# Four preparations moved in a fused transformer-and-recurrence kernel: one block for setup and attention, W_emb by pieces, W_hh split in the middle slots, W_ih loaded by pieces, the last three pairs written out

## The diff under test

The setup and the attention become one block. The setup's tiles lie in tiles that the attention uses later. In the new order each engine starts with an opening sequence, then runs slots 0 to 31, then a closing sequence written out for pairs 28 to 31 (`N3` to `N0`). W_emb comes in four pieces, each with its semaphore, and the embedding's matmuls go piece by piece. The coupling is turned and split in slot 0, W_out in slots 0 and 1 with its low part on VectorE. W_hh comes in twelve pieces of 128x512, one in each of the slots 4 to 15, rounded by ScalarE straight from float32 with the scale, and with its low part on VectorE. W_ih comes in three groups of four such pieces, loaded in slots 28, 30 and 31 and split in slot 31 and in the closing sequence. The last pair's softmax takes its exponentials in one instruction, after a subtraction and before a sum on VectorE, and its shifted copy `x1` has a place of its own.

```diff
+        def load_whh(k):
+            if k < 4:
+                sp.wait_ge(cp_lo, KC)
                 sp.wait_ge(wo_lo, 1)
+            need(sp, whh_lo, k - 3)
+            sp.dma_start(stage[k % 4], W_hh[k // 3 * PART:(k // 3 + 1) * PART, k % 3 * D:(k % 3 + 1) * D]).then_inc(whh_in[k % 4], 16)
+
+        def load_wih(g):
+            if g == 0:
+                sp.wait_ge(whh_lo, WHH_PIECES)
+            elif g == 1:
+                sp.wait_ge(xy_T, NP)
             else:
+                sp.wait_ge(xn_ready, NP)
                 sp.wait_ge(ssq_done, NP * 2)
+                sp.wait_ge(qkv_done, (NP - 1) * 3)
+            for c in range(KC):
+                sp.dma_start(wih32[g][c], W_ih[c * PART:(c + 1) * PART, g * D:(g + 1) * D]).then_inc(wih_in[g], 16)
...
+            if 0 <= i + 2 - WHH_FROM < WHH_PIECES:
+                load_whh(i + 2 - WHH_FROM)
+            if i == NP - 4:
+                load_wih(0)
+            if i == NP - 2:
+                load_wih(1)
             if p := pair(-2):
                 load_rows(p, 1)
+            if i == NP - 1:
+                load_wih(2)
+
+        sp.dma_start(condtok, cond).then_inc(cond_in, 16)
+        for c in range(KC):
+            sp.dma_start(we32[c], W_emb[c * PART:(c + 1) * PART, :]).then_inc(wemb_in[c], 16)
+        for p in FIRST2:
+            load_x(p)
+        for c in range(KC):
+            sp.dma_start(wq32[:, c, :], W_qkv[c * PART:(c + 1) * PART, :]).then_inc(wqkv_in[c], 16)
+        sp.dma_start(cp32, coupling.rearrange("(c p) n -> p c n", p=PART)).then_inc(cp_in, 16)
+        sp.dma_start(wo32, W_out.rearrange("(c p) n -> p c n", p=PART)).then_inc(wo_in, 16)
+        sp.wait_ge(rows_ready, 1)
+        sp.dma_start(rows_dram, i0h).then_inc(rows_out, 16)
+        load_x(THIRD)
+        sp.wait_ge(rows_out, 16)
         run(sp, slot)
+        load_rows(N1, 0)
+        move_x1(N2)
+        load_rows(N1, 1)
+        load_rows(N0, 0)
+        move_x1(N1)
+        load_rows(N0, 1)
+        move_x1(N0)
...
     @block.gpsimd
...
+        shift_x(FIRST2[0])
+        low_x(FIRST2[0])
         run(pool, slot)
+        low_x1(N2)
+        add_taps(N3, 0)
+        add_taps(N3, 1)
+        pool.wait_ge(qk_T, NP)
+        nc.gpsimd.memset(x1_last[:, 1, :, KC - 1, :, :], 0.0).then_inc(last_blank, 1)
+        norm_p(N0)
+        add_taps(N2, 0)
+        add_taps(N2, 1)
+        low_x1(N1)
+        low_x1(N0)
+        for p in (N1, N0):
+            add_taps(p, 0)
+            add_taps(p, 1)
...
+        def high_whh(k):
+            act.wait_ge(whh_in[k % 4], 16 * (k // 4 + 1))
+            a(whh_piece(k, 0), stage[k % 4], scale=WS).then_inc(whh_hi, 1)
+
+        def high_wih(g, c):
+            act.wait_ge(wih_in[g], 16 * KC)
+            act.wait_ge(qkv_done, (NP - 1) * 3 + g + 1)
+            a(wih_piece(g, c, 0), wih32[g][c], scale=WS).then_inc(wih_hi, 1)
...
+        def exps_at_once(p):
+            act.wait_ge(sub_done, 1)
+            a(S[:, :, :], S[:, :, :], ACT.Exp, scale=-1.0).then_inc(exp_done, 1)
...
+            if 0 <= i - WHH_FROM < WHH_PIECES:
+                high_whh(i - WHH_FROM)
+            if i == NP - 1:
                 for c in range(KC):
+                    high_wih(0, c)
+
+        act.wait_ge(cond_T, 1)
+        a(condT[:, :, :], psC).then_inc(cond_kept, 1)
+        for p in FIRST2:
+            squares_x(p)
+            guess(p.n, X)
+        high_wq(0)
+        high_wq(1)
+        keep_xT(FIRST2[0])
+        high_wq(2)
+        high_wq(3)
+        high_x(FIRST2[0])
         run(act, slot)
+        high_x1(N2)
+        high_qk(N0, 0)
+        high_qk(N0, 1)
+        high_wih(1, 0)
+        high_wih(1, 1)
+        high_p(N1, 0)
+        high_p(N1, 1)
+        exps_at_once(N0)
...
     @block.vector
...
+        grid()
+        for p in FIRST2:
+            means(X, None, p)
+            newton(p.n, X)
+            scale_x(p)
+        weights_of_taps()
+        low_wq(0)
+        low_wq(1)
+        modulation()
+        modulate(FIRST2[0])
+        low_wq(2)
+        low_wq(3)
+        gains_and_seeds()
         run(dve, slot)
+        build(N2, 0, range(KC))
+        low_qk(N0, 0)
+        low_qk(N0, 1)
+        build(N2, 1, range(KC))
+        least(N0)
+        subtract_least(N0)
+        low_p(N1, 0)
+        low_p(N1, 1)
+        sum_p(N0)
+        invert_sum(N0)
+        low_o(N1)
+        weigh_taps(N2, 0)
+        weigh_taps(N2, 1)
+        for c in range(KC):
+            low_wih(0, c)
+        build(N1, 0, range(KC))
+        residual(N1)
+        build(N1, 1, range(KC))
+        low_p(N0, 0)
+        low_p(N0, 1)
+        for c in range(KC):
+            low_wih(1, c)
+        low_o(N0)
+        for c in range(KC):
+            low_wih(2, c)
+        residual(N0)
+        weigh_taps(N1, 0)
+        build(N0, 0, range(KC))
+        weigh_taps(N1, 1)
+        build(N0, 1, range(KC))
+        weigh_taps(N0, 0)
+        weigh_taps(N0, 1)
...
     @block.tensor
...
+        embed(0)
+        embed(1)
+        pe.wait_ge(w1_ready, 1)
+        for c in range(KC):
+            last = nc.tensor.transpose(psW[:, c, :], w1[:, c * PART:(c + 1) * PART], ident[0:B, 0:B])
+        last.then_inc(w1_T, 1)
+        embed(2)
+        turn_x(FIRST2[0])
+        embed(3).then_inc(emb_done, 1)
+        turn_x(FIRST2[1])
         run(pe, slot)
+        turn_qk(N0)
+        scores(N0)
+        turn_p(N1)
+        sample(N2, 0)
+        sample(N2, 1)
+        mix(N1, 0)
+        mix(N1, 1)
+        proj(N1)
+        turn_p(N0)
+        mix(N0, 0)
+        mix(N0, 1)
+        proj(N0)
+        for p in (N1, N0):
+            sample(p, 0)
+            sample(p, 1)
```

More of the change, by code:

```diff
@@ L87, in program @@
             biasT=sb("biasT", [PART, KC]), biasF=sb("biasF", [PART, KC, B]), alphas=sb("alphas", [PART, 1]), pshift=sb("pshift", [PART, 1]))
[L88 to L99, removed]
+        with ExitStack() as s:
+            attention_and_sampling(nc, s, XR, condT, ident, Wx, later, x, cond, W_emb, b_emb, g_norm, W_qkv, g_q, g_k, W_out, W_ih, W_hh,
+                                   b_ih, b_hh, coupling, bias, rows_dram)
@@ L100, in program @@
         with ExitStack() as s:
             recurrences(nc, s, XR, condT, later, out)
[L104 to L226, removed]
-        dve.wait_ge(small_in, 16 * (5 + 2 * (PART // DH)))
-        v.tensor_tensor(brz[:, :], bihT[:, 0:2 * KC], bhhT[:, 0:2 * KC], ALU.add).then_inc(brz_done, 1)
-        v.tensor_scalar(seedN[:, 0, :, :], bhhT[:, 2 * KC:3 * KC].unsqueeze(2).broadcast_to([PART, KC, B]), WS, None, ALU.mult)
-        v.tensor_scalar(seedN[:, 1, :, :], bihT[:, 2 * KC:3 * KC].unsqueeze(2).broadcast_to([PART, KC, B]), WS, None, ALU.mult)
-        v.tensor_scalar(later["biasF"][:, :, :], biasT[:, :].unsqueeze(2).broadcast_to([PART, KC, B]), 1.0, None, ALU.mult)
-        dve.wait_ge(brz_done, 1)
-        v.tensor_scalar(seedRZ[:, :, :, :].rearrange("p g c b -> p (g c) b"), brz[:, :].unsqueeze(2).broadcast_to([PART, 2 * KC, B]),
-                        WS, None, ALU.mult)
-        v.tensor_scalar(gqk[:, :], gq[:, 0:1], gq[:, 1:2], -float(DH) ** -0.5, ALU.mult, ALU.mult)
-        dve.wait_ge(emb_done, 1)
-        for c in range(KC):
-            v.tensor_scalar(modA[:, c, :], psE[:, c, :], bemb[:, c:c + 1], 1.0, ALU.add, ALU.add).then_inc(mod_step, 1)
-            v.tensor_scalar(modB[:, c, :], psE[:, KC + c, :], bemb[:, KC + c:KC + c + 1], None, ALU.add)
-        dve.wait_ge(mod_step, KC)
-        for c in range(KC):
-            v.tensor_scalar(modA[:, c, :], modA[:, c, :], gnorm[:, c:c + 1], None, ALU.mult)
-    @block.tensor
-    def _(pe):
-        pe.wait_ge(consts, 2)
-        pe.wait_ge(cond_in, 16)
-        for c in range(KC):
-            last = nc.tensor.transpose(psC[:, c, :], condtok[:, c * PART:(c + 1) * PART], ident[0:B, 0:B])
-        last.then_inc(cond_T, 1)
-        pe.wait_ge(w1_ready, 1)
-        for c in range(KC):
-            last = nc.tensor.transpose(psW[:, c, :], w1[:, c * PART:(c + 1) * PART], ident[0:B, 0:B])
-        last.then_inc(w1_T, 1)
-        pe.wait_ge(cond_kept, 1)
-        pe.wait_ge(wemb_in, 16)
-        for m in range(2 * KC):
-            for c in range(KC):
-                last = nc.tensor.matmul(psE[:, m, :], we32[:, c, m * PART:(m + 1) * PART], condT[:, c, :],
-                                        start=(c == 0), stop=(c == KC - 1))
-        last.then_inc(emb_done, 1)
@@ L266, in attention_and_sampling @@
-def attention_and_sampling(nc, ctx, XR, ident, keep, later, x, rows_dram, W_out, coupling, W_hh, W_ih):
+def attention_and_sampling(nc, ctx, XR, condT, ident, Wx, later, x, cond, W_emb, b_emb, g_norm, W_qkv, g_q, g_k, W_out, W_ih, W_hh,
+                           b_ih, b_hh, coupling, bias, rows_dram):
     B, T, D = x.shape
@@ L275, in attention_and_sampling @@
     NP = B // 2
+    N0, N1, N2, N3 = (Pair(NP - d, (NP - d) // 2, (NP - d) % 2) for d in (1, 2, 3, 4))
+    FIRST2 = [Pair(n, 0, n) for n in range(2)]
+    THIRD = Pair(2, 1, 0)
```

(164 more changed lines are left out.)

225 lines of the change are left out of this document (129 added, 96 removed).

## The program it belongs to

```python
x = x + attention(x, cond, ...)      # 16 heads of 32, 64 tokens, modulated RMS norm, o + o @ W_out
x = x + sample(x, cond)              # 1-D grid sampling along D, grid = cond: w0*x[i0] + w1*x[i0+1]
x = x + gru(cond, x, W_ih, W_hh)     # scan over the 64 tokens, h0 = cond
x = x + oscillator(cond, cond, x, coupling, bias)  # scan over 64 steps, four RK4 stages each
# x (64, 64, 512) f32; cond (64, 512); W_emb (512, 1024); W_qkv, W_ih, W_hh (512, 1536);
# W_out, coupling (512, 512)
# modulation: scale, shift = split(cond @ W_emb + b_emb); xn = rms(x, g_norm) * (1 + scale) + shift
```

## Where the time went without the edit

| | |
|---|---|
| device time, median of 3 (lowest, highest) | 1648.12 us (1647.46, 1651.53) |
| profiled execution: its own time / its span | 1647.89 / 1646.1 us |
| mean granted TensorE clock | 0.978 |
| busy: PE, PEld, DVE, ACT, POOL | 94%, 84%, 82%, 58%, 42% |
| DMA | 53.60 MB, mean 33 GB/s |
| 0 to 130 us: PE busy in windows of 10 us | 1.1, 8.9, 5.2, 3.6, 10.0, 5.5, 6.3, 7.2, 9.6, 6.1, 6.4, 9.9, 9.9 |
| 130 to 600 us: PE busy | 99% to 100% |
| 650 to 740 us: PE busy in windows of 10 us | 0.3, 5.2, 3.7, 7.1, 5.4, 5.0, 6.5, 5.8, 9.7 |

### Its profile

The page is one execution under the profiler, slowest core; times in us unless marked ns, Lnnn a source line. Parts: engine busy times, 40 slices in busy tenths (PEclk is TensorE's granted clock), DMA queues, the critical chain, the costliest instruction groups (busy, mean ns, idle before and its releaser), DMA issues.

```text
span 1646.1 us, 96481 instructions
## 1 busy us (share of the span) xinstructions
PE 1541.6 (94%) x42458; PEld 1379.9 (84%) x42458; DVE 1343.4 (82%) x3314; ACT 956.4 (58%) x2947; POOL 696.3 (42%) x833
## 2 busy tenths in 40 slices
PE   4789999999999997569999999999999999999995
PEld 4457777777777775469999999999999999999994
DVE  4478888888888886338999999999999999998897
ACT  3766676666676665425555555555555555555553
POOL 2445444455444454344433444444434444433442
PEclk9999999999999999679999999999999999999999
DMA  6301111111111111200000000000000000000001
GB/s 203 103 28 42 49 42 44 41 47 44 48 41 44 41 35 56 76 8 8 15 15 15 14 15 14 14 15 14 14 14 13 13 14 14 15 14 14 15 14 15
DMA packets 97076, 53.60 MB, mean 33 GB/s; under 512 B 77040, under 2 KB 85360, under 8 KB 96656
## 3 DMA queue, kind: packets, MB, share of 16 engines
q1 hardware_dynamic: 96208, 47.41, 11.3%
q0 software_dynamic: 448, 0.02, 0.1%
HBM read 30.56 MB, written 8.45 MB: 24 GB/s over the span
## 4 chain that ended last, share of the span: by engine, by line
PE 54%; DVE 1%; issue 1%; POOL 0%; ACT 0%; POOLq 0%; ACTq 0%; DVEq 0%
PE ps_RZ L1027 22%; PE ps_F L1054 14%; PE ps_N L1027 11%; PE ps_F L1059 7%; DVE ps_S L1194 0%; DVE rest L1194 0%; DVE ts L1219 0%; DVE cub L1223 0%; ACT ps_T L1091 0%; POOL en L1332 0%; DVE ps_E L1194 0%; DVE qst L1194 0%; DVE Qs L1318 0%; DVE Hf L1215 0%; DVE P L1311 0%
## 5 line engine op out<-in xcount | busy, mean ns | idle before, releaser
L1054 PE MATMUL ps_F<-ts,Cp 128*128 128x64 f16 x8192 | 281.2, 193 | 11.7 <-ACT ts L1091 11.5
L1054 PEld LDWEIGHTS ps_F<-ts,Cp 128*128 128x128 f16 x8192 | 256.6, 98 | 12.7 <-ACT ts L1091 12.4
L829 PE MATMUL psQ<-Wx,front 128*128 128x512 f16 x1152 | 265.4, 381 | 0.0
L1091 ACT ACTIVATE ts<-qst 128x256 f16<-128x256 f32 x192 | 80.1, 417 | 313.3 <-DVE qst L1194 313.3
L829 PEld LDWEIGHTS psQ<-Wx,front 128*128 128x128 f16 x1152 | 110.6, 98 | 116.9 <-issue 1.6
L1027 PE MATMUL ps_RZ<-xs,Wx 128*128 128x64 f16 x6144 | 201.5, 193 | 2.4 <-POOL xs L1336 2.4
L1027 PE MATMUL ps_RZ<-hs,Whh 128*128 128x64 f16 x6144 | 200.2, 193 | 0.6 <-POOL hs L1332 0.4
L1027 PEld LDWEIGHTS ps_RZ<-xs,Wx 128*128 128x128 f16 x6144 | 189.4, 98 | 3.5 <-POOL xs L1336 3.3
L1027 PEld LDWEIGHTS ps_RZ<-hs,Whh 128*128 128x128 f16 x6144 | 188.0, 98 | 0.9 <-POOL hs L1332 0.6
L1332 POOL TENSOR_TENSOR en<-rz,dn 128x256 f32<-128x256 f32 x64 | 46.8, 731 | 283.0 <-issue 271.7
L1059 PE MATMUL ps_F<-ts,Cp 128*128 128x64 f16 x4096 | 161.5, 193 | 0.1
(11 more groups left out here) (168 smaller groups left out, 3402.2 us busy)
## 6 DMA issues: line engine op xcount, KB each, us to landing
front<-in_x SPq DMA_DIRECT2D x32, 256.0 KB, 2.6
rows<-rows_dram SPq DMA_DIRECT2D x64, 128.0 KB, 2.9
out<-ot SPq DMA_DIRECT2D x512, 16.0 KB, 1.8
x<-x SPq DMA_DIRECT2D x32, 224.0 KB
XR<-in_L_cond_W_qkv SPq DMA_DIRECT2D x4, 768.0 KB, 15.2
room<-in_L_cond_W_hh SPq DMA_DIRECT2D x4, 768.0 KB, 4.3
front<-in_L_cond_W_ih SPq DMA_DIRECT2D x4, 768.0 KB, 7.2
XR<-in_L_cond_W_emb SPq DMA_DIRECT2D x1, 2048.0 KB, 9.8
```

The costliest lines, as they stand in the source:

```text
L829: last = mm(psQ[:, n, :], xn[p.u][:, i, c, :], Wqkv[:, j, c, n * D:(n + 1) * D], start=(c == 0 and t == 0), stop=(c == KC - 1 and t == 2))
L1054: mm(psF[:, s % 2, m, :], Cp[:, i, c, m * PART:(m + 1) * PART], ts_[:, 0, c, :], start=(c == 0 and m == 0 and i == 0), stop=False, skip_gr ...
L1091: return nc.scalar.activation(out, in_, f, **k)
```

## Measured

The edit saved 2.4% of the run time.

| | before | after |
|---|---|---|
| device time, median of 4 (lowest, highest) | 1648.01 us (1647.46, 1651.53) | 1608.6 us (1607.33, 1609.89) |
| profiled execution: its own time / its span | 1647.89 / 1646.1 | 1609.89 / 1608.1 |
| mean granted TensorE clock | 0.978 | 0.984 |
| busy PE, DVE, ACT, POOL | 94%, 82%, 58%, 42% | 96%, 84%, 58%, 42% |

The ratio is 0.9756 with a 95% interval of 0.9739 to 0.9774: 39.4 us faster.

A forecast was written before the change was run, and what follows sets the result against it. TensorE was taken to bound the middle, latency the start, and VectorE to be the busy engine at the end. Terms: -16 - 14 - 22 + 1 = -51, from 1648 to 1597 us, range 1584 to 1612.

The forecast's parts named there:

- Start of the attention: Path to the first projection at 43.00 us: W_emb by pieces starts the embedding about 6 us earlier; 16 us saved.
- Slots 0 to 3: First four slots, 77.6 us, full of W_hh and W_out splitting ahead of the attention's own work: 14 us saved.
- Closing: Stretch from 649.23 to 721.5 us, 72 us holding about 35 of TensorE work: 22 us saved.
- Middle slots 4 to 31: TensorE sets the pace at 18.88 us a slot; W_hh pieces in twelve slots add only 1 us.
- four full slots less three samplings: Estimate for slots 0 to 3: four full slots less three samplings of 3.9 us each are 63.8 us.
- This allowance: Mixing and output projection that early slots lack, unsized, left for waits and for coupling work moved into slot 0.
- modulation by about 23 us, its shift and split by 27: Opening, before the first projection: modulation expected by about 23 us, its shift and split by 27; 16 us saved.
- the only way to end slower: W_hh pieces and new W_ih order hold TensorE over 1.9 us a slot in 28 slots: 1650 us; slower 0.02.
- The three places: Where the change acts: the middle +1 us, the start -16 us with slots 0 to 3 -14 us, the end -22 us.
- the 14.55 us wait: Closing of the old kernel: the first sampling waited 14.55 us behind three W_ih loads.
- the closing's forecast of 50 us: Closing after the change: last taps near 45 us; with slower-clocked matmuls and handoffs, 50 us taken.
- the causes that I named for the old closing: Sampling waits of 14.55 us behind W_ih loads and 7.45 for a shift; ScalarE held by W_ih and per-head exponentials.

## Afterwards

### Why the prediction was right in its direction and too large by three tenths

The kernel became 39.4 us faster, where 51 were forecast, at 1608.6 us inside the range of 1584 to 1612.

**Main cause.** The change took waits off TensorE in three stretches: 21.0 us in the closing (from the end of slot 31 to the first matmul of the recurrences), 13.7 before the first projection and 8.1 in slots 0 to 3. It paid 3.3 of them back in the middle slots. The two largest pieces that a run isolates are W_hh's preparation gone from slots 0 to 3, 13.4 us there less the 3.3 in the middle, and W_ih's loads no longer ahead of a shift in the transfer queue, 9 to 12 us.

- Start of the attention, forecast 16 us, measured 13.7: the first projection moved from 43.00 to 29.28 us. With all of W_emb awaited before the first embedding matmul it moved back to 36.08, so the pieces are worth 6.8 us; the other 6.9 go with the block boundary gone and the first tile normalised beside the embedding, which were not run apart.
- Slots 0 to 3, forecast 14 us, measured 8.1. Moving W_hh alone out of them in the old kernel took them from 77.6 to 64.2 us, 13.4 less. The coupling and W_out, prepared inside these slots in the changed kernel, and a slower first projection took 5.3 of that back.
- Closing, forecast 22 us, measured 21.0. In the old kernel, leaving W_ih out (neither loaded nor split) took the closing from 72.6 to 61.0 us, and only issuing its three first loads behind the shift of pair 29's copy took it to 62.9. With its code unchanged this stretch took 69.9 in another profile, so W_ih is worth 9 to 12 us. Its cost was a shift of 0.26 MB that queued behind 2.3 MB of a weight whose first matmul came 60 us after the sampling that waited. Computing pair 31's scores ahead of pair 29's sampling brought 2.2 us more, too little to be told from the scatter. The last pair's own tile is worth 2.0 us in the stretch where it acts, by the chain of one trace, and the short softmax, all of pair 31's exponentials in one instruction, nothing that shows (52.1 us without it, 51.6 with it). The rest, some 5 us, goes with the order written out on ScalarE, VectorE and GpSimd; no run isolates it.
- Middle slots 4 to 31, forecast +1 us, measured +3.3.

**What failed, by its size.**

*Slots 0 to 3: four full slots less three samplings are 63.8 us, and the missing mixing and projection is left for waits and for the coupling.* This allowance was used twice. With W_hh moved alone the four slots took 64.2 us: the waits of the filling pipeline already used all of it. The changed kernel also prepares the coupling and W_out there, and the four took 69.5. Slot 0 took 15.1 us against 11.6. Of this, 2.7 us are the first projection, whose first 12 matmuls, after 3.16 us of waiting, took 5.3 us where 12 later ones take 2.75; and 1.9 us are the coupling's transpositions on TensorE, in part offset by shorter waits and faster turns. Slot 1 took 17.4 us against 15.8, because its scores waited where they had not (ScalarE, then TensorE):

```profile
45.05 1.91 ACT L404 ACTIVATE Wo<-room 128x2048 f16<-128x2048 f32 x1 [2.79 <-DVE room L724]
...
47.69 0.65 ACT L404 ACTIVATE qkT<-psA,gqk 128x512 f16<-128x512 f32 x1
...
49.78 0.97 PE L932 MATMUL psB<-qkT 32*64 32x64 f16 x96 [1.78 <-DVE qkT L592]
```

ScalarE's rounding of W_out had waited for VectorE, which was busy with the coupling's low parts. So it came into slot 1, ahead of the rounding of query and key, and the scores waited 1.78 us. W_out's low part on VectorE, 3.29 us from 60.90, cost next to nothing: slot 2 took 17.4 us against 17.3.

*Start: modulation by about 23 us, its shift and split by 27.* Here the shift is the modulation's addition, and the split gives the tile's two float16 parts. They ended at 29.2. The chain was right, but GpSimd's two steps of it ran beside VectorE's splitting of W_qkv. VectorE and GpSimd in the kernel after:

```profile
23.94 4.27 DVE L702 SCALAR_TENSOR_TENSOR Wx<-Whh,Wx 128x1536 f16<-128x1536 f32 x2
24.11 2.48 POOL L362 TENSOR_TENSOR front<-front,modB 128x512 f32<-128x512 f32 x1 [13.29 <-DVE front L696]
...
27.34 1.88 POOL L368 TENSOR_TENSOR front<-front 128x512 f16<-128x512 f32 x1 [0.74 <-ACT front L404]
```

The shift took 2.48 us and the split 1.88, against 1.05 and 1.15 in the kernel before: 2.2 us, the whole of the miss. VectorE's two splits ran 23.94 to about 25.7, and then:

```profile
25.61 2.60 DVE L702 SCALAR_TENSOR_TENSOR Wx<-Whh,Wx 128x1536 f16<-128x1536 f32 x1
```

The page "SBUF — State Buffer" of the Trainium skill, section "Who interferes with whom", says that VectorE and GpSimd share a pair of ports that one of them holds for a whole instruction, also where a VectorE operation has two inputs in SBUF and the GpSimd operation reads SBUF. The trace agrees: the splitting has two such inputs, the GpSimd step beside it took 2.4 times as long and ended 0.9 us after the first split, which fits a step of 1.05 us that begins when the split is over; the second split took 2.60 us where one took 1.76 with GpSimd idle. No run kept the two apart, so the whole 2.2 us is put down to it by this trace alone.

*Middle: twelve slots get one W_hh piece each, ScalarE and VectorE have room there, so only 1 us.* Room on average is not room at that place. VectorE was 82% busy, but the piece of 0.68 us stood just ahead of modulation and of the low parts of query and key, which the scores wait for, and TensorE had no slack: 0.28 us in each of 12 slots. With the piece moved to where VectorE idles 1.0 us the middle took 528.5 us, as before. As the only way to end slower I had named these pieces holding TensorE in every middle slot at over 1.9 us; it happened in 12 slots, at a seventh of that price.

**What held.** The three places, the order of their sizes, the queue as the cause of the 14.55 us wait, and the closing's forecast of 50 us. Counted from its start, pair 31's output projection began at 29.6 us, its shift was issued at 39.3 and the last tap was added at 50.2, where near 30, near 39 and 45 to 50 were forecast; the recurrences began at 51.6. It held partly by balance: of the causes that I named for the old closing, W_ih's work on ScalarE hardly counted (62.9 us with it and 61.0 without W_ih), and the exponentials per head cost nothing that shows.
